# A routed expert layer on one core: the bookkeeping of each tile moves from GpSimd to VectorE and ScalarE

**Profile.** One profiled execution on the slowest core, in us unless ns is written; L12 is line 12 of the kernel. 1 busy time (PEld: TensorE's weight loads), 2 busy tenths in 40 slices (PEclk: granted clock), 3 DMA queues, 4 the chain that ended last, 5 costly groups with the idle time before them and its releaser, 6 DMA issues.

```text
span 645.8 us, 21029 instructions
## 1 busy us (share of the span) xinstructions
PE 515.3 (80%) x7476; PEld 465.3 (72%) x7476; DVE 341.4 (53%) x805; ACT 328.9 (51%) x707; POOL 297.4 (46%) x586
## 2 busy tenths in 40 slices
PE   3899998798933698787887798788788977699783
PEld 2685583687833688777877797788688977698783
DVE  2454264568578555454554555545544553455462
ACT  1233233465433275565765676657655765657530
POOL 1003000002222566666656666666666666576671
PEclk9999998589565698898998999989988988989896
DMA  9900008200003054542332453344247786983243
GB/s 163 217 1 1 1 17 215 64 11 20 15 14 94 27 136 130 140 108 73 94 92 78 111 153 106 110 108 116 73 108 179 188 222 147 214 214 90 72 106 87
DMA packets 60172, 66.44 MB, mean 103 GB/s; under 512 B 7510, under 2 KB 55961, under 8 KB 60137
## 3 DMA queue, kind: packets, MB, share of 16 engines
q1 hardware_dynamic: 51854, 48.89, 30.9%
q0 software_dynamic: 6624, 15.87, 9.1%
q10 hardware_dynamic: 1658, 1.21, 1.0%
HBM read 58.06 MB, written 7.89 MB: 102 GB/s over the span
## 4 chain that ended last, share of the span: by engine, by line
POOL 32%; issue 26%; PE 23%; DVE 8%; DMA 5%; POOLq 3%; ACT 2%; DVEq 0%; SPq 0%
PE ps L478 19%; POOL xg L1184 11%; POOL picks_dram L1255 7%; POOL term L1209 3%; POOL fetch L1216 3%; POOL slot_gate L1221 3%; POOL pair_sum L1211 2%; POOL store_f L1222 2%; DMA picks_dram<-o_sb,store 2%; PE ps L718 2%; DMA pixels<-in_x_dram 2%; POOL store L1223 2%; DMA xg<-xn_dram,fetch 1%; POOLq L1204 1%; POOLq L1199 1%
## 5 line engine op out<-in xcount | busy, mean ns | idle before, releaser
L478 PE MATMUL ps<-xt,ew_use 64*128 64x128 f32 x2412 | 172.3, 284 | 2.5 <-DVE xt L1605 2.4
L478 PE MATMUL ps<-ew_use,ht 64*128 64x192 f32 x1584 | 164.5, 358 | 0.0
L478 PEld LDWEIGHTS ps<-xt,ew_use 64*128 64x128 f32 x2412 | 157.5, 194 | 4.6 <-DVE xt L1605 4.0
L1095 ACT ACTIVATE ht<-ps,b_t 128x128 f32<-128x128 f32 x402 | 111.2, 375 | 83.1 <-PE ps L478 81.1
L478 PEld LDWEIGHTS ps<-ew_use,ht 64*128 64x128 f32 x1584 | 146.7, 208 | 0.3
L1079 ACT COPY ew_use<-ew_sb 128x1152 f32 (+1 forms) x68 | 79.4, 1167 | 79.5 <-PE ps L478 71.5
L1184 POOL DMA_INDIRECT xg<-xn_dram,fetch x70 | 78.0, 1114 | 54.5 <-POOL fetch L1216 54.5
L1255 POOL DMA_INDIRECT picks_dram<-o_sb,store x66 | 80.8, 1224 | 43.0 <-POOL store L1223 35.1
L839 PE MATMUL ps<-cst,xg 64*128 64x64 f32 x408 | 27.9, 239 | 74.7 <-DMA xg<-xn_dram,fetch 40.7
L1646 DVE TENSOR_TENSOR place<-slot_rel,cst 98x1024 bf16<-98x1024 f32 x70 | 86.0, 1229 | 2.7 <-DVE list_col L1643 0.3
L1678 DVE TENSOR_SCALAR o_sb<-ps,slot_gate 128x192 f32<-128x192 f32 x66 | 27.6, 418 | 109.5 <-DMA picks_dram<-o_sb,store 57.6
(11 more groups left out here) (231 smaller groups left out, 650.7 us busy)
## 6 DMA issues: line engine op xcount, KB each, us to landing
ew_sb<-in_L_ffn_W_dram SPq DMA_DIRECT2D x64, 288.0 KB
ew_sb<-in_L_ffn_W_dram SPq DMA_DIRECT2D x32, 576.0 KB
picks<-picks_dram SPq DMA_DIRECT2D x7, 588.0 KB
pixels<-in_x_dram SPq DMA_DIRECT2D x21, 112.0 KB, 10.5
xg<-xn_dram,fetch POOLq DMA_INDIRECT x70
picks_dram<-o_sb,store POOLq DMA_INDIRECT x66
w_sb<-in_L_tok_w_dram SPq DMA_DIRECT2D x2, 384.0 KB, 10.3
xn_dram<-hn SPq DMA_DIRECT2D x8, 73.5 KB
```

The lines of the kernel that those rows point to most:

```text
L478: return pe.matmul(o, lhs, rhs, start=start, stop=stop)
L1095: act.activation(ht[:, u, m], ps[:, 2 * u + half, r * SLOTS:(r + 1) * SLOTS], ACT.Gelu, bias=b1_cols[:, bass.ds(e * MC + m, 1)]).then_inc( ...
```

**Starting point.**

| what | before |
|---|---|
| time, median of 3 | 644.97 us |
| profiled execution: time / span | 647.58 us / 645.8 us |
| TensorE matmul busy | 515.3 us (80%) |
| VectorE busy | 341.4 us (53%) |
| ScalarE busy | 328.9 us (51%) |
| GpSimd busy | 297.4 us (46%) |
| mean granted TensorE clock | 0.894 |
| chain that ended last | GpSimd 32%, issue 26%, TensorE 23%, VectorE 8%, DMA 5% |
| ScalarE busy from 320 to 400 us (14 tiles) | 50.73 us |
| idle of TensorE before turns, 240 to 620 us | 33.6 us for "issue", 32.7 us for gathers |

**Reference program.**

```python
xn = layernorm(h)                                # 784 x 192
gate = topk_gates(xn @ Wg, 2) * topk_gates(xn @ We[g], 4)   # 8 picks a token
for each picked expert e:
    y += gate_e * (gelu(xn @ W1[e] + b1[e]) @ W2[e] + b2[e])  # 192 -> 768 -> 192
out = h + y
```

**Modification.** The values in the list matmuls are now prepared so that plain sums are the offsets: three columns add up to the row to gather, three to the row to store, three to the gate. VectorE sums each three over both PSUM halves in one pass (`sum_list`), casts the first sum to the gather's offset (`row_offsets`) and takes the maximum of the second with a spare row for empty slots (`store_offsets`). The spare rows lie at the head of `picks_dram` now. ScalarE scales the first half of the output (`half_ready`); VectorE scales the second and adds. GpSimd keeps the gather and the scatter.

```diff
-LIST_W = 8
+LIST_W = 9
+META = 3
...
+            def sum_list(r):
+                return dve.tensor_reduce(list_sb[:, r], ps[:, 4:6, DIM:DIM + LIST_W].rearrange("p a (m k) -> p m a k", m=META),
+                                         mybir.AxisListType.XY, ALU.add)
+            def row_offsets(w, r):
+                dve.tensor_copy(fetch[:, w:w + 1], list_sb[:, r, 0:1]).then_inc(fetch_ready, 1)
+            def store_offsets(u, r):
+                dve.tensor_scalar(store[:, r:r + 1], list_sb[:, r, 1:2], c("spare")[:, u:u + 1], None, ALU.max).then_inc(meta_ready, 1)
...
                             dve.wait_ge(list_done, t + AHEAD + 1)
-                            dve.wait_ge(meta_ready, t + 1)
-                            read_list(ring_pos(j, AHEAD, AHEAD))
-                            make_place(t + AHEAD + 1, ring_pos(j, AHEAD + 1, 2), done)
+                            dve.wait_ge(o_free[u], q * (8 * STEP) + 16 * (j // 2 + 1))
+                            wait_small(done, sum_list(ahead), 1)
+                            row_offsets(ring_pos(j, AHEAD, AHEAD), ahead)
+                            store_offsets(u, ahead)
+                            make_place(t + AHEAD + 1, ring_pos(j, AHEAD + 1, 2), done + 1)
                             dve.wait_ge(xt_done, t + 3)
                             copy_tokens(ring_pos(j, 2, 2))
-                            dve.wait_ge(mm2_done, t + 1)
-                            dve.wait_ge(o_free[u], q * (8 * STEP) + 16 * (j // 2 + 1))
-                            wait_small(done, dve.tensor_scalar(o_sb[:, u], ps[:, 6, 0:DIM], slot_gate[:, r, 1:2], None, ALU.mult), 3)
-                            dve.scalar_tensor_tensor(out=o_sb[:, u], in0=ps[:, 7, 0:DIM], scalar=slot_gate[:, r, 1:2], in1=o_sb[:, u],
+                            dve.wait_ge(half_ready, t + 1)
+                            dve.scalar_tensor_tensor(out=o_sb[:, u], in0=ps[:, 7, 0:DIM], scalar=list_sb[:, r, META - 1:META], in1=o_sb[:, u],
                                                      op0=ALU.mult, op1=ALU.add).then_inc(o_ready, 1)
... ScalarE, behind refill_w1 and the wait for mm2_done:
+                            act.wait_ge(meta_ready, t + 1)
+                            act.wait_ge(o_free[u], q * (8 * STEP) + 16 * (j // 2 + 2))
+                            act.activation(o_sb[:, u], ps[:, 6, 0:DIM], ACT.Copy, scale=list_sb[:, r, META - 1:META]).then_inc(half_ready, 1)
... GpSimd:
-                            pool.wait_ge(list_taken, t + AHEAD + 2)
+                            pool.wait_ge(fetch_ready, t + AHEAD + 1)
                             pool.wait_ge(xt_done, t + 1)
-                            read_fetch(w, u, done)
-                            pool.wait_ge(fetch_ready, t + AHEAD + 1)
                             hold()
                             gather(w)
-                            pool.wait_ge(o_free[u], q * (8 * STEP) + 16 * (j // 2 + 1))
-                            read_meta(u, w, ring_pos(j, AHEAD, RING), done + FETCH_STEPS)
-                            pool.wait_ge(meta_ready, t + 1)
                             pool.wait_ge(o_ready, t + 3)
                             hold()
                             pool.indirect_dma_start(picks_dram, ...
... VectorE, once, behind the scan that makes `order`:
-            link(dve.tensor_copy(part[3], order[:].rearrange(by_chunk, e=ALL_E)))
+            for i, (step, own) in enumerate(((16, 0), (PICKS * 96, 1))):
+                link(dve.scalar_tensor_tensor(out=part[3 + i], in0=order_v, scalar=float(step),
+                                              in1=token_v[:, :, own:own + 1].to_broadcast([TC, NC, ALL_E]), op0=ALU.mult, op1=ALU.add))
```

More of the change, by code:

```diff
@@ L44 @@
 MAX_STEPS = -(-TOKENS // SLOTS)
-LIST_W = 8
+LIST_W = 9
+HEAD_ROWS = 2 * SLOTS
+META = 3
 RB = 2
@@ L61 @@
               token=NC * 3, tie_e=EXPERTS * EXPERTS, tie_g=GROUPS * GROUPS, steps=MAX_STEPS,
-              tile=1, spare=2, keys=2 * LIST_W, restart=NC * ALL_E, first=TABLE)
+              tile=1, spare=2, restart=NC * ALL_E, first=TABLE)
 AT, _at = {}, 0
@@ L96, in constants @@
     token = np.zeros((TC, NC, 3))
-    token[:, :, 0] = t[:, None]
-    token[:, :, 1] = np.arange(NC)[None, :]
-    token[:, :, 2] = 1.0
+    token[:, :, 0] = t[:, None] + 2 * np.arange(NC)[None, :]
+    token[:, :, 1] = 96 * np.arange(NC)[None, :]
+    token[:, :, 2] = HEAD_ROWS
     put("token", token)
@@ L106, in constants @@
     put("tile", np.arange(128)[:, None])
[L107 to L111, removed]
+    put("spare", np.arange(128)[:, None] + SLOTS * np.arange(2)[None, :])
     put("restart", np.broadcast_to(np.where(np.arange(NC * ALL_E) % ALL_E == 0, -PICKS, 0) * (np.arange(NC * ALL_E) > 0), (128, NC * ALL_E)))
@@ L251, in vit_moe_program @@
         list_col = sb("list_col", [TC, 2, NC, LIST_W], BF16)
-        list_sb = sb("list_sb", [SLOTS, AHEAD, LIST_W])
-        term = sb("term", [SLOTS, AHEAD, LIST_W])
-        pair_sum = sb("pair_sum", [SLOTS, AHEAD, LIST_W // 2])
+        list_sb = sb("list_sb", [SLOTS, RING, META])
         fetch = sb("fetch", [SLOTS, AHEAD], I32)
-        store_f = sb("store_f", [SLOTS, 2])
         store = sb("store", [SLOTS, RING], I32)
-        slot_gate = sb("slot_gate", [SLOTS, RING, 2])
         xg = sb("xg", [SLOTS, AHEAD, DIM + LANE])
@@ L319, in vit_moe_program @@
         o_free = [sem(f"o_free{u}") for u in range(2)]
-        first_place, first_list, list_taken = sem("first_place"), sem("first_list"), sem("list_taken")
-        fetch_chain, pe_turns = sem("fetch_chain"), sem("pe_turns")
+        first_place, first_list = sem("first_place"), sem("first_list")
+        half_ready, pe_turns = sem("half_ready"), sem("pe_turns")
         tiles_over, pool_turns = sem("tiles_over"), sem("pool_turns")
@@ L425, in _ @@
                 sp.dma_start(xn_dram[g * TC:(g + 1) * TC, DIM:], hn[:, g, 0:LANE]).then_inc(xn_stored, 16)
-            picks_v = picks_dram[0:PICKS * TOKENS, :].rearrange("(k g t) d -> k t g d", k=PICKS, t=TC)
+            picks_v = picks_dram[HEAD_ROWS:, :].rearrange("(k g t) d -> k t g d", k=PICKS, t=TC)
             even_landed, odd_landed = sp.alloc_register("even_landed"), sp.alloc_register("odd_landed")
@@ L434, in landed @@
                 sp.reg_alu(even_landed, even_landed, 16, ALU.mult)
-                sp.reg_alu(even_landed, even_landed, 16, ALU.add)
+                sp.reg_alu(even_landed, even_landed, 32, ALU.add)
                 sp.reg_alu(odd_landed, end, 1, ALU.logical_shift_right)
                 sp.reg_alu(odd_landed, odd_landed, 16, ALU.mult)
-                sp.reg_alu(odd_landed, odd_landed, 16, ALU.add)
+                sp.reg_alu(odd_landed, odd_landed, 32, ALU.add)
                 sp.wait_ge(o_free[0], even_landed)
@@ L874, in _ @@
             make_list(0, 0)
-            pe.wait_ge(list_taken, 2)
+            pe.wait_ge(meta_ready, 1)
             make_list(1, 1)
@@ L881, in _ @@
             last.then_inc(combt_done, 1)
-            pe.wait_ge(list_taken, 3)
+            pe.wait_ge(fetch_ready, 2)
             make_list(2, 0)
-            pe.wait_ge(list_taken, 4)
+            pe.wait_ge(fetch_ready, 3)
             make_list(3, 1)
-            pe.wait_ge(list_taken, 5)
+            pe.wait_ge(fetch_ready, 4)
             pe.wait_ge(xg_ready[1], 16)
@@ L902, in _ @@
                             up(u, ring_pos(j, 1, W1_USE), range(1, TRIO))
-                            pe.wait_ge(list_taken, t + AHEAD + 2)
+                            pe.wait_ge(fetch_ready, t + AHEAD + 1)
                             w = ring_pos(j, 2, AHEAD)
@@ L1130, in _ @@
                             t = q * STEP + j
+                            u, r = ring_pos(j, 0, 2), ring_pos(j, 0, RING)
                             gelu(t + 1, ring_pos(j, 1, 2), owners[j + 1])
@@ L1187, in _ @@
             for u in range(2):
-                pool.dma_start(o_sb[:, u], consts[:, 0:DIM]).then_inc(o_free[u], 16)
+                for part in range(2):
+                    pool.dma_start(o_sb[:, u, part * DC:(part + 1) * DC], consts[:, 0:DC]).then_inc(o_free[u], 16)
             for i, rows in enumerate((slice(32, 64), slice(64, 128))):
@@ L1193, in _ @@
             pool.wait_ge(xn_stored, 32 * NC)
-            FETCH_STEPS, META_STEPS = 2, 2
             def hold():
                 pool.sem_inc(pool_turns, 1)
[L1201 to L1223, removed]
             for w in range(AHEAD):
-                pool.wait_ge(list_taken, w + 2 if w else 1)
-                read_fetch(w, w % 2, FETCH_STEPS * w)
                 pool.wait_ge(fetch_ready, w + 1)
                 gather(w)
-            read_terms(0, 0, FETCH_STEPS * AHEAD)
-            for w in range(AHEAD):
-                read_meta(w % 2, w, w, FETCH_STEPS * (AHEAD + 1) + META_STEPS * w)
             pool.wait_ge(table_ready, 1)
@@ L1240, in _ @@
                             t = q * STEP + j
-                            steps_of = FETCH_STEPS + META_STEPS
```

(56 more changed lines are left out.)

**Outcome.** Change in run time: -12.1%.

| what | before | after |
|---|---|---|
| time, median | 645.58 us (4 runs, 642.67 to 649.54) | 567.33 us (4 runs, 565.2 to 572.12) |
| ratio | | 0.8795 (95% interval 0.8719 to 0.887) |
| profiled execution: span | 645.8 us | 566.8 us |
| first result tile, start of VectorE's last pass | 225.67 us | 229.69 us |
| last result tile, start of that pass | 620.82 us | 551.34 us |

The 79.0 us between the two spans are 73.5 us of loop and 9.5 us of tail, less 4.0 us that the part ahead of the loop took longer.

A forecast was written before the change was run, and what follows sets the result against it. The prediction took GpSimd's round to bound the tile loop at 6.08 us a tile. From 645 us it took 47 us for the loop and 8 us for the tail, giving 590 us, range 572 to 611 us.

The forecast's parts named there:

- The main cause: Tile loop: GpSimd sets the pace; five small operations removed, about 2.5 us, let its round fall under 4 us.
- The failing step: Tile loop: a tile takes 5.35 us in place of 6.08, saving 47 us over 65 rounds.
- VectorE's addition: Between list sums and token copy: a wait, cast and maximum add 0.45 us, making the round 5.15 us.
- VectorE's way of 3.52 us: First rounds: list sum at 226.05, next matmuls at 229.57 released by the token copy; round 4.6 to 4.7 us.
- ScalarE's pass: Tile loop: about 0.45 us on nearly 4 makes some 5 us a tile, holding up VectorE's last pass a little.
- its way to a round of over 6.2 us: Tile loop: VectorE's longer stretch and ScalarE's pass chain through both output halves; about 650 us. Slower overall: 0.03.
- The tail: Behind the loop: the last store, issued some 11 us after its data, goes out at once; about 8 us saved.
- Late weights: Milder rival: weights for experts of a single tile come no faster than DMA queues bring them; 610 us, no chance given.

**Why the forecast had the direction and the cause, and was too small.**

**The main cause, as forecast.** The kernel went from 645.58 to 567.33 us because GpSimd's round had set the pace and no longer does. Six small operations a tile, each with a wait behind it (the forecast counted five), made a GpSimd round of 5.39 us at its shortest. A tile took 6.08 us in the mean, and gathers came late to TensorE. From 240 to 620 us GpSimd almost never waited for another engine, 3.3 us in all:

```profile
POOL picks_dram L1255 <- DVE o_sb L1679: 3.3, 5, 0.7
```

With six such operations put back on GpSimd, and VectorE's and ScalarE's new work left as it is, the kernel took 658.85 us. TensorE then was busy 198 of 240 us as before the change (197), not 231. With three put back it took 568.35 us.

**The failing step: 5.35 us for the new round, measured 4.95.** The forecast took the first rounds before the change, 4.6 to 4.7 us, as set by VectorE's way from the list sum to the token copy, and added 0.45 us for the wait, the cast and the maximum, which gave 5.15 us before ScalarE's part. The addition was well sized: the shortest time from list sum to token copy rose from 2.45 to 2.81 us and the median from 2.62 to 3.06. What it was added to was wrong: TensorE's own work filled those first rounds. The forecast read them from a weight load that waited 0.32 us for the token copy, but the matmuls did not wait. The timeline of the kernel before has them end to end:

```profile
227.19 0.36 PE L839 MATMUL ps<-cst,xg 64*128 64x64 f32 x6
227.37 2.19 PE L478 MATMUL ps<-ew_use,ht 64*128 64x192 f32 x24
229.57 0.94 PE L478 MATMUL ps<-xt,ew_use 64*128 64x128 f32 x12
...
231.97 0.35 PE L839 MATMUL ps<-cst,xg 64*128 64x64 f32 x6
```

The group of 2.19 us ends at 229.56, and from this tile's turn to the next it is 231.97 - 227.19 = 4.78 us, of which TensorE was busy 4.76 us, at a granted clock of 1.00. With the first half of the output put back on VectorE, and the cast and maximum still there, TensorE was busy 79.59 of 80 us and the round was 4.77 us. So VectorE's addition had slack to fall into, where the forecast put all of it on TensorE's path. VectorE's way of 3.52 us, which the forecast read there, held a stall besides: elsewhere in the same trace it took 3.12 us (389.95 to 393.07). The step is worth 65 x 0.40 = 26 us; the forecast, 590, was 23 us above the measured 567.

**ScalarE's pass, forecast as a small loss, measured as one.** The forecast had 0.2 us a tile. Without that pass (VectorE scaling both halves) the kernel took 556.74 us and the round was 0.18 us shorter. The change would have been better without this part. The forecast's reason was a ScalarE round of some 5 us, but its own terms, nearly 4 us and 0.45, make under 4.5, and ScalarE was busy 197.3 of 240 us after the change, or 4.05 us a tile. So the size of 0.2 us was luck. That the pass holds up VectorE's last pass was right: after the change VectorE waited for it 59 times from 240 to 540 us, 55.7 us in all. The chain of the changed kernel shows a path through the pass (start, us, what):

```profile
367.06 2.59 PE ps L472 x52
...
371.43 0.47 ACT ew_use L1069
...
372.39 0.41 ACT o_sb L1131
...
373.17 0.18 DVE list_sb L1549
...
374.83 1.23 DVE place L1621
376.06 0.48 DVE xt L1580
...
376.58 2.59 PE ps L472 x52
```

The matmuls of one tile release ScalarE's Gelu and weight copy, then its pass over the output, VectorE's half, the next list sum, `place`, the token copy, and the matmuls two tiles on. These two rounds took 9.52 us, about what TensorE's own work takes (2 x 4.77), so there is little slack on this path, and a delay on it reaches TensorE. Without the pass ScalarE's share of the chain fell from 10% to 1% and TensorE's rose from 38% to 70%. The forecast named that chain as its way to a round of over 6.2 us, far too long.

**The clock, not in the forecast.** The granted clock from 240 to 480 us was 0.95 before and 1.00 after, and 0.94 again with GpSimd's six operations back. From 240 to 620 us TensorE's matmuls stood idle 67 us ahead of the turns before the change, and 70 us with the six operations back. The two levels are 1.2 and 2.4 GHz. TensorE's matmul time fell by 21.0 us in all (515.3 to 494.3) for the same 7476 matmuls. This gain isn't separate from the cause: it came and went with the waits. The Trainium skill, "TensorE: Matmul & The Clock Gate", section "What's actually happening", says that a monitor sets the clock by how busy the array has lately been; the trace agrees, as the clock came back when the idle time ahead of the turns went. The forecast's miss doesn't lie here: the first rounds that it read ran at the fast level already.

**The tail, 8 us forecast, 9.5 measured.** Behind the loop, before the change, GpSimd's operations ran against VectorE's sums of 1.76 us, and the last store left 11.2 us after its data; now it leaves after 0.82 us. With the six operations back it was 11.6 us again.

**Ahead of the loop, nothing forecast, 4.0 us lost in the profiled pair.** VectorE prepares two columns instead of one there; the second pass alone is 1.26 us:

```profile
194.49 1.26 DVE L1527 SCALAR_TENSOR_TENSOR list_src<-order,cst 98x256 bf16<-98x256 f32 x1
```

The start of the loop moved between 227.4 and 235.9 us over the five profiles that share this code (the changed kernel and four variants of it), with a granted clock of 0.61 to 0.71 from 120 to 200 us, so the 4.0 us are not exact, and rounds rather than spans are compared above.

**Late weights, not seen.** The forecast's case for 610 us was that weights come no faster than the queues bring them. From 480 to 545 us the queues moved 200 GB/s, where they moved 186 from 480 to 560 us before the change; the round was 5.0 us there against 4.9 from 240 to 480 us, and the trace lists no wait for weights from 240 to 540 us.

**What to carry to other kernels.**

An engine that is busy only 46% of the time can set the pace, when its work is short operations with waits between them and something long hangs on the last; add its round up by start times, not by busy time. When that round goes, the next one is the longest of the other engines' rounds, so give each addition first to the slack it falls into, and look at whether the matmuls waited, and not only their weight loads. A part of a change that moves work "to balance" should be tried alone: here the move of half the output to ScalarE cost 11 us of what the rest brought.

**What the runs showed of the hardware.**

A gather by GpSimd follows its small operations late. In the loop 0.79 to 0.81 us of idle stood between a cast and the gather behind it, and 0.30 us in the changed kernel, where no such operation comes ahead. It is not a fixed cost: ahead of the loop, in the kernel before, gathers followed their casts after 0.27 to 0.48 us. Why was not looked into.

A small GpSimd operation that starts while VectorE's `place` runs ends with it. The timeline of the kernel before:

```profile
395.70 1.23 DVE L1646 TENSOR_TENSOR place<-slot_rel,cst 98x1024 bf16<-98x1024 f32 x1
396.08 0.90 POOL L1209 TENSOR_TENSOR term<-list_sb,cst 128x8 f32<-128x8 f32 x1
```

An operation that takes 0.22 us alone took 0.90 and ended at 396.98, `place` at 396.93. Gathers are held in the same way. The timeline of the changed kernel:

```profile
369.90 1.23 DVE L1621 TENSOR_TENSOR place<-slot_rel,cst 98x1024 bf16<-98x1024 f32 x1
370.13 1.83 POOL L1182 DMA_INDIRECT xg<-xn_dram,fetch  x1 [0.30 <-issue]
```

It took 1.83 us in place of 1.0 and ended 0.83 us after `place`. The mean gather rose from 1114 to 1474 ns with the change, and GpSimd still had time left: it waited 1.77 to 2.11 us ahead of the stores near 375 us. The Trainium skill, "SBUF — State Buffer", section "Who interferes with whom", says that a VectorE instruction with two SBUF inputs contends with a GpSimd instruction that reads SBUF; the small operations, which end with `place`, agree. For the gather it is the offsets that GpSimd reads, if the same rule is at work; no run here separates that.
